# Expert weights copied once into fused rows in DRAM, and three transfers per tile instead of four

### What does this kernel compute?

```python
# mixer, for each direction (inner width 256, 16 states)
dA  = exp(dt[..., None] * A);  dBu = dt[..., None] * B[:, :, None, :] * u[..., None]
h   = dA_t * h + dBu_t;        y_t = einsum("bdn,bn->bd", h, C_t)     # over 1024 steps
# experts
top_vals, top_idx = top_k(x @ Wg + bg, 2);  w = softmax(top_vals)
h = einsum("td,edh->eth", x, W0) + b0          # W0, W1: 8 x 128 x 512
g = silu(einsum("td,edh->eth", x, W1) + b1)
y = einsum("eth,ehd->etd", h * g, W2) + b2     # W2: 8 x 512 x 128
out = einsum("te,etd->td", combine, y)
```

### Which lines change?

Two scratch tensors in DRAM hold, for each expert, the gate and up rows side by side, and the down matrix with the four blocks of one partition side by side. In the first sequence's iteration, at every second step from step 8, one of 24 copies within DRAM (256 KB each) fills them. A tile then loads gate and up in one transfer, the bias in one, and the down matrix in one.

```diff
-W_DMAS = 4
+W_DMAS = 3
+LAID = {8 + 2 * j: j for j in range(3 * E)}
...
+    if k in LAID:
+        events.append(("lay", 0, LAID[k]))
...
-        w0 = sb("w0", [P, W_RING, HID])
-        w1 = sb("w1", [P, W_RING, HID])
+        w01 = sb("w01", [P, W_RING, 2, HID])
...
+        w_first = nc.dram_tensor("w_first", [E, P, 2, HID], F32).ap()
+        w_second = nc.dram_tensor("w_second", [E, P, HB, D], F32).ap()
...
+                        sp.wait_ge(weights_laid, 16 * 3 * E)
...
-                sp.dma_start(w_of(at, "g"), a["W1"][bass.ds(e, 1), :, :].rearrange("o d h -> d (o h)")).then_inc(done, 16)
+                sp.dma_start(w_both(at), w_first[bass.ds(e, 1)].rearrange("o d w h -> d (o w) h")).then_inc(done, 16)
                 sp.dma_start(bias[:, slot, :], bias_rows[bass.ds(e, 1), :, :].rearrange("o r c -> r (o c)")).then_inc(done, 16)
-                sp.dma_start(w_of(at, "h"), a["W0"][bass.ds(e, 1), :, :].rearrange("o d h -> d (o h)")).then_inc(done, 16)
-                sp.dma_start(w2[:, slot], a["W2"][bass.ds(e, 1), :, :].rearrange("o (j p) d -> p (o j) d", p=P)).then_inc(done, 16)
+                sp.dma_start(w2[:, slot], w_second[bass.ds(e, 1)].rearrange("o p j d -> p (o j) d")).then_inc(done, 16)
+
+            def lay(j):
+
+                e, part = divmod(j, 3)
+                if part < 2:
+                    sp.dma_start(w_first[e, :, part, :], a[("W1", "W0")[part]][e]).then_inc(weights_laid, 16)
+                else:
+                    sp.dma_start(w_second[e], a["W2"][e].rearrange("(j p) d -> p j d", p=P)).then_inc(weights_laid, 16)
...
+                    elif name == "lay" and b == 0:
+                        lay(*arg)
```

More of the change, by code:

```diff
@@ L434, in build @@
         y_sorted = [nc.dram_tensor(f"y_sorted_{i}", [SLOTS, D], F32).ap() for i in range(2)]
+        w_first = nc.dram_tensor("w_first", [E, P, 2, HID], F32).ap()
+        w_second = nc.dram_tensor("w_second", [E, P, HB, D], F32).ap()
         bias_rows = nc.dram_tensor("bias_rows", [E, ROWS3, BIAS], BF16).ap()
         mamba_loaded, ffn_loaded = sem("mamba_loaded"), sem("ffn_loaded")
+        weights_laid = sem("weights_laid")
         way_loaded = [sem(f"way_loaded_{i}") for i in range(2)]
@@ L536, in w_of, with w_both @@
             if place < W_RING:
-                return (w1 if name == "g" else w0)[:, place, :]
+                return w01[:, place, 0 if name == "g" else 1, :]
             return rows_bc[:, place - W_RING, 0 if name == "g" else 1, :]
+        def w_both(at):
+            place = W_PLACES[at][0]
+            return w01[:, place] if place < W_RING else rows_bc[:, place - W_RING]
         def row(q, k):
```

### What did one profiled run look like?

One profiled execution on the slowest core, in us unless ns is written; L12 is line 12 of the kernel. 1 busy time (PEld: TensorE's weight loads), 2 busy tenths in 40 slices (PEclk: granted clock), 3 DMA queues, 4 the chain that ended last, 5 costly groups with the idle time before them and its releaser, 6 DMA issues. The chain is left out here.

```text
span 2542.3 us, 41619 instructions
## 1 busy us (share of the span) xinstructions
PE 2121.4 (83%) x12906; PEld 1573.5 (62%) x12906; DVE 1882.2 (74%) x2557; ACT 1944.0 (76%) x3638; POOL 1971.4 (78%) x1394
## 2 busy tenths in 40 slices
PE   6787767988889888888888888888888898888994
PEld 3555545666666666666666566666666676667762
DVE  3999987887877787776877788777777778785211
ACT  6888866887887878888787978878788887776342
POOL 4999988777988779886889769887798878894312
PEclk8898788998999989998999989999899989999996
DMA  5444435665566656566566655665566666665762
GB/s 174 165 159 162 152 119 192 206 211 174 190 222 201 191 194 207 182 215 181 190 205 210 195 184 185 220 212 179 188 209 201 209 197 195 201 203 170 217 198 67
DMA packets 325644, 478.42 MB, mean 188 GB/s; under 512 B 32024, under 2 KB 207408, under 8 KB 325424
## 3 DMA queue, kind: packets, MB, share of 16 engines
q1 hardware_dynamic: 317232, 458.97, 56.7%
q0 software_dynamic: 8192, 16.79, 2.1%
HBM read 445.82 MB, written 29.83 MB: 187 GB/s over the span
## 5 line engine op out<-in xcount | busy, mean ns | idle before, releaser
L1102 POOL TENSOR_TENSOR state<-state,rows_bc 128x1024 f32<-128x1024 f32 x512 | 1204.5, 2360 | 122.0 <-DVE last L1291 107.2
L663 PE MATMUL y_acc<-ident,state 128*128 128x128 f32 x4096 | 572.2, 286 | 125.2 <-POOL state L1102 124.7
L663 PEld LDWEIGHTS y_acc<-ident,state 128*128 128x128 f32 x4096 | 489.9, 148 | 179.7 <-POOL state L1102 152.9
L1283 DVE TENSOR_TENSOR_SCAN state<-decay,last,drive 128x512 f32<-128x512 f32 x400 | 501.5, 1274 | 108.0 <-ACT decay L852 52.6
L1283 DVE TENSOR_TENSOR_SCAN state<-decay,drive 128x512 f32<-128x512 f32 x400 | 477.7, 1215 | 90.1 <-ACT decay L852 74.0
L1091 POOL TENSOR_TENSOR drive<-dtu,rows_bc 128x512 f32<-128x512 f32 x288 | 367.8, 1277 | 74.8 <-DMA rows_bc<-bc_rows 70.4
L805 PE MATMUL scratch<-xsT,w 128*128 128x128 f32 x2704 | 403.1, 293 | 0.0
L805 PEld LDWEIGHTS scratch<-xsT,w 128*128 128x128 f32 x2704 | 337.6, 196 | 88.5 <-issue 88.5
L840 ACT ACTIVATE decay<-dt,a_neg 128x512 f32<-128x512 f32 x512 | 361.4, 713 | 20.3 <-POOL dt L1109 19.2
L1260 DVE TENSOR_TENSOR drive<-dtu,rows_bc 128x512 f32<-128x512 f32 x512 | 348.9, 681 | 3.2 <-DMA rows_bc<-bc_rows 0.3
L696 PE MATMUL scratch<-xnT,in_u 128*128 128x512 f32 x512 | 270.4, 677 | 58.5 <-DVE place L1345 32.6
(11 more groups left out here) (153 smaller groups left out, 2981.8 us busy)
## 6 DMA issues: line engine op xcount, KB each, us to landing
rows_bc<-bc_rows SPq DMA_DIRECT2D x512, 512.0 KB, 4.4
w<-in_W SPq DMA_DIRECT2D x522, 256.0 KB
xs<-x_sorted SPq DMA_DIRECT2D x184, 64.0 KB, 3.9
y_sorted<-ys SPq DMA_DIRECT2D x88, 128.0 KB, 3.9
rows_bc<-in_W SPq DMA_DIRECT2D x30, 256.0 KB
xn<-in_x SPq DMA_DIRECT2D x8, 512.0 KB, 7.7
res<-in_x SPq DMA_DIRECT2D x8, 512.0 KB, 6.3
out<-x SPq DMA_DIRECT2D x8, 512.0 KB, 5.2
```

The lines of the kernel that those rows point to most:

```text
L663: mm = pe.matmul(y_acc[:, i, h * P:(h + 1) * P], state[:, k % 4, h, i * P:(i + 1) * P], ident[:], start=False, stop=(n == N - 1), is_trans ...
L1102: pool.tensor_tensor(state[:, k % 4], state[:, k % 4], rows_bc[:, row(q, k), 1:2, :].to_broadcast([P, NH, CH]), ALU.mult).then_inc(product ...
L1283: dve.tensor_tensor_scan(state[:, k % 4, h, :], decay, drive, last[:, n, h:h + 1] if s % NC else 0.0, ALU.mult, ALU.add).then_inc(scan_rea ...
```

### How long did it take before?

| | before |
|---|---|
| median of 3 executions | 2544.52 us |
| time of the profiled execution | 2544.19 us |
| its span in the profile | 2542.3 us |
| TensorE matmul busy | 2121.4 us (83%) |
| VectorE busy | 1882.2 us (74%) |
| ScalarE busy | 1944.0 us (76%) |
| GpSimd busy | 1971.4 us (78%) |
| mean granted TensorE clock | 0.921 |
| hardware DMA queue: packets, MB, share of 16 engines | 317232, 458.97, 56.7% |
| all packets: under 512 B, under 2 KB, under 8 KB | 32024, 207408, 325424 |

### What happened to the run time?

Run time went down by 0.53%.

| | before | changed |
|---|---|---|
| median | 2546.05 us (6 executions, 2544.18 to 2552.52) | 2534.99 us (6 executions, 2528.73 to 2540.81) |
| ratio, 95% interval | | 0.9947 [0.9925, 0.9969] |
| span of the profiled execution | 2542.3 us | 2536.1 us |
| hardware DMA queue: packets, MB, share | 317232, 458.97, 56.7% | 226608, 465.25, 56.3% |
| all packets: under 2 KB | 207408 | 114736 |

A forecast was written before the change was run, and what follows sets the result against it. The prediction took no engine to be full where scans and expert tiles overlap (DMA engines busy 0.63 of the time). Its sum was 2544.5 - 10 (row waits) - 1 (tail) + 3 (copies) = 2536.5 us; it predicted 2537, between 2520 and 2552 us.

The forecast's parts named there:

- the tail: From the last scan's start to the end: one issue of 0.34 us less and a slightly shorter load, 1 us gained.
- the wait for rows: GpSimd's wait for its B and C rows, 70.4 us over 288 drives: about 20 us expected to go.
- that half comes back: Of the 20 us saved at GpSimd's rows, half returns as its wait for VectorE, leaving 10 us.
- I take the difference to come from the down matrix's 512-byte pieces: With expert tiles, the added 50 GB/s cost 0.19 of the DMA engines instead of 0.15; 2 KB pieces free that 0.04.
- 0.5 us of engine time for each tile: DMA time freed by longer down-matrix pieces: 11 us for each sequence of 23 tiles; row loads come that much sooner.
- the saved issue of 0.34 us: One issue leaves the chain of waits after the last scan, part of the 1 us counted there.
- the price of the copies: 24 copies in the first sequence take 37 us of DMA engine time, 1.5 us each; 3 us counted as lost.
- The strongest way to the other side: First sequence: 24 row delays of 1.5 us, later saving swallowed by VectorE waits; 2555 to 2570 us; slower: 0.19.

The follow-up runs named there:

- quarters: The changed kernel with its fused gate and up load cut into four transfers of 32 partitions, six transfers for each tile: 2588.41 us, ratio 1.0166.

### Why the prediction came out right, and where its reasons were off

The prediction was 2537 us, from a sum of 2536.5, with 0.56 for faster; six executions measured 2534.99 us, ratio 0.9947 [0.9925, 0.9969], and a second set 0.9950 [0.9932, 0.9969].

**The main cause.** The gain comes mainly with the transfer that the fused gate and up load saves for each of 184 tiles, and part of that is the sync engine's time: from the start of a tile's first transfer to the end of its last the engine took 1.42 us instead of 1.82 us, at the median. Putting gate and up back into two transfers, with the copies and the down matrix's new rows kept, took the ratio to 0.9997 [0.9982, 1.0011]: all of the gain was gone. A second pair is weaker: with the down matrix in 512-byte pieces on both sides, the fused load was worth 0.16% (0.9988 to 0.9972), which isn't resolved. Adding 0.60 us of sync time to each tile, with every transfer and packet kept, took the ratio from 0.9950 to 0.9992, 10.7 us. Scaled to the 0.40 us that the change saves this is an estimate of 7 us of the gain's 12.7 us (0.50% of 2546, by the ratio); joining the two intervals (0.0042 plus or minus 0.0026) gives 3 to 12 us. What the rest is, the DMA engines' side of one transfer less, the 4 KB pieces of gate and up, or the down matrix's pieces, stays open: its size is that of the intervals.

**Not shown: by which wait the time comes back.** A row load does go out sooner behind a tile (1.48 instead of 1.88 us after the tile's first transfer). But GpSimd's wait for rows, 70.4 us before, was 63.9 us with gate and up apart, where nothing was gained, and 70.1 us with the down matrix in 512-byte pieces, where 0.28% was. With the sync engine delayed the last scan began no later than in the changed kernel (2310.4 against 2310.7 and 2320.4 us), and the stretch from there to the end, in which no rows are loaded, took 5 us longer (230.9 against 225.4 and 226.2 us), with a wait for weights in its chain. By these single profiled executions some 5 of the delay's 8 to 11 us stand in the tail, while of the change's own gain only some 2 us do (227.8 us before, 225.4 and 226.2 us after). Ahead of the last scan the delay thus cost 3 to 6 us, which scaled to 0.40 us is an estimate of 2 to 4 us of the 9 to 11 us that the change gains there. How much of that runs through the rows isn't resolved.

**Right in its numbers: the wait for rows, and that half comes back.** The prediction put the gain into GpSimd's wait for its rows and expected about 20 us less of 70.4 us; it fell to 52.6 us (55.8 in another execution). It counted half as lost to the wait for VectorE, and net 10 us; the idle time ahead of the state product rose from 122.0 to 133.9 us (128.6 in the other), and the medians gave 11 us in all. The two idle times together fell by 5.4 and 7.6 us, less than that. As said above, the runs don't show that the gain runs through this wait.

**Wrong: why the rows come sooner.** The step that failed is "I take the difference to come from the down matrix's 512-byte pieces", with its 0.5 us of engine time for each tile. The median packets took 27 ns (512 bytes), 84 ns (2 KB) and 159 ns (4 KB) on one of 16 engines, which makes 0.19 us for the down matrix and 0.07 us for gate and up, half of the estimate; by the hardware queue's share of the span the new loads without copies freed 0.18 us for each tile. And the down matrix's long pieces brought nothing by themselves: with them kept and gate and up apart the ratio was 0.9997, without them and with the fused load 0.9972. With gate and up of the kernel before read in 512-byte pieces, 0.14 us more for each tile by the same share, the kernel took 1.0012 [0.9994, 1.003] of the time before. The prediction saw the saved issue of 0.34 us, but counted it only in the tail, once, and not ahead of the loads behind 184 tiles. That its 20 us came out right was luck: a term put too high stood in for one left out.

**Wrong: the price of the copies.** The sum held 3 us for them, from 37 us of engine time. Their engine time was 19 us (the DMA share of 270 us went from 0.44 to 0.51), and none of it showed: with the copies and the old loads the kernel took 2543.59 us, 0.9988 [0.9976, 1.0]; with the new loads and no copies it was no faster than with them (0.9972 against 0.9950). The DMA engines, at 0.44 of their time in the first sequence and 0.51 with the copies, had room. The strongest way to the other side, copies that delay the rows of the tight first sequence, did not happen; by its own terms, 24 times 1.5 us on top of 2544.5 us, it would have given 2580 us and not 2570 if all of it counts.

**About right: the tail.** Forecast 1 us; the stretch from the last scan's start to the end was 227.8 us before and 225.4 and 226.2 us in two executions of the changed kernel, some 2 us.

### What carries over to other kernels?

Where loads queue behind one another on one issuing engine, look at how long it is busy with a group of them, from the first issue to the next load that something waits for, and multiply by how often it happens; here fusing two transfers paid although no byte was saved and no engine was full. Price the pieces and the transfers by separate runs, for a fused load changes both. And don't take a wait for the time: here 18 us less of it went with 11 us, and with the sync engine delayed it grew back by 16 us, while some 5 of the 8 to 11 us that were lost stood in the tail, where nothing waits for rows. Look at each stage's length too.

### What did the runs show of the hardware that I had not expected?

- Cutting a load of 128 partitions at partition 64 made the same packets slower, and the DMA share rose from 0.62 to 0.68 (0.67 in quarters) at 200 GB/s. The 2 KB packets took 128 ns on average, the 4 KB ones 211 ns; in the changed kernel it was 100 and 197 ns, and with 0.60 us of sync time added and nothing cut 112 and 196 ns. The kernel took 30 us more, and 54 us with quarters; by the estimate of 18 us for each us of sync time, its 0.88 us more explain 16 of the 30. To split a load by columns, as gate and up apart do (0.62), costs less than by partitions.
- A tile's issues took the sync engine longer with smaller pieces: 1.82 us with gate and up in 2 KB pieces, 1.99 us in 512-byte pieces, both with four transfers. The down matrix's issue alone took 0.34 us with 2 KB pieces and 0.39 us with 512-byte pieces.
- Copies of 6.3 MB within DRAM, a piece of 256 KB every second step, ran beside the scans of the first sequence at no measurable cost.
